# Reordering the expert blocks of a graph-attention and mixture-of-experts kernel: 27, 27 and twelve pairs instead of 33, 33 and six

## The chip, the cores and the metric
The kernel runs on one core of one Trainium2 chip. The metric is device time in microseconds (us) of one execution. The time before is the median of three runs; the profile is one further execution with its own time. Engines are named as in the profile: PE is TensorE, DVE VectorE, ACT ScalarE, POOL GpSimd, SP SyncE.

## The reference, cut to what matters
`x` holds 4096 rows of 512 floats. The first layer adds a masked attention over all rows. The second layer sends each row to 2 of 8 experts:

```python
x = x + gnn(layernorm(x), key, value, adj, Wq, bq, Wk, bk, Wv, bv, Wm, bm)
# ffn, on xn = layernorm(x)
gate = softmax(xn @ Wg + bg)
topk_vals, topk_idx = top_k(gate, 2)            # of 8 experts, then made to sum to 1
y = einsum('bsi,eoi->bseo', xn, We) + be
x = x + einsum('bso over the two chosen experts', y, gate_sparse)
```

## The kernel before, in words
The attention works tile by tile: 32 tiles of 128 rows. After a tile's attention its row `x1` is stored to the output, normalized, and written ("scattered") by POOL into a table in device memory, `slots[h]`, at a slot of each of the two experts chosen for it. Tiles 0 to 15 are half 0 (`slots[0]`, output 0), tiles 16 to 31 are half 1. Each row of the table holds the 512 values, the row number (`tok_id`) and the gate (`tok_gate`).

The expert stage follows. It consists of *blocks* of 128 table rows of one expert: `BLOCKS` is 39 for each half, so `SEQ` is 78 steps. A block that no expert needs is a spare one: its rows are dummies, whose additions are dropped. The list `OF_HALF` gives the half of each step; it is all that sets the order. The k-th block of a half is the k-th step with that half in the list. `lead` is the first `LEAD` steps (all half 0), `rest` the others. Each engine goes through the steps in this order:

- SP, `load_block(st)`: loads the 128 table rows into one of `TOKS` = 16 buffers. For half 0 and k below `TURNED` = 33 the rows have already been transposed during the attention stage and come from `turned_rows`, with a small second load for ids and gates (lines 667 and 668). For half 0 and k of 33 or more it is a DMA transpose out of `slots[0]` (lines 662 and 664). For half 1 it is one plain load out of `slots[1]` (line 660), and PE does the transposing. A load waits until the step 16 before it has been used.
- PE, `turn_block(st)` and `multiply_block(st)`: half 1 alone needs four transposes (line 1849), done `AHEAD` = 2 steps early: ahead of the matmuls of step s stands the turn of step s+2, which waits for the load of s+2. Then twelve 128x512 matmuls (lines 1666 to 1668).
- ACT and DVE, `block_hi` and `block_lo`: for half 1 they split the transposed rows into two fp16 parts, also two steps ahead. `block_lo` waits for the load and copies ids and gates for both halves.
- DVE `block_bias` (line 1616) adds the expert's bias, ACT `block_gate` (line 1095) multiplies by the gate into one of `RING` = 16 output buffers.
- POOL `add_block(st)` (line 860): an indirect DMA that adds the 128 rows of the block to the output rows named by `tok_id`. Additions of one half may touch the same row. So the addition waits for that of the nearest step of the same half 3 to 5 steps back, and for those 1 or 2 steps back only where the register `overlap` says that the blocks can share rows.

Half 1 can't be loaded as soon as the blocks start. In the loop over `lead`, the last two tiles are still being routed: DVE works out the table of half 1 in pieces after steps 12 to 16. `mark_blocks(1)`, after step 15, ends with line 1467, which sets `tables_done` to 2. POOL scatters the last two tiles after its steps 3, 4, 6 and 7. After all loads of `lead`, SP calls `pad_regions(1)`: it waits for `tables_done` to be 2 and stores eight blocks of pad rows, 257 KB each, behind the last row of each expert (line 631). It then waits for the last scatters and for the landing of these eight stores (`padded[1]`, line 654 is where its wait is shown), and only then loads the first block of half 1. SP issues all of these from one instruction stream, in order.

Of the kernel before, what the change touches and what calls it, by code (L numbers as in the profile page):

```python
# [19 lines left out]
def graph_attention_moe_kernel(nc, x, adj, keyT, valueT, Wq, bq, Wk, bk, Wv, bv, WmT, bm, Wg, bg, WeT, be, outs):  # L20
# [33 lines left out]
    DUMMY = E * REGION  # L54
    BLOCKS = (2 * NH + E * (P - 1)) // P
    SEQ = HALVES * BLOCKS
    LEAD, PAIRS = 33, 6
    WARM = 40
    AT_ONCE = 3
    WEIGHTS_AT = (0, 3, 5, 6)  # L60
# [1860 lines left out]
```

## Time and profile before

| | us |
|---|---|
| median of three runs | 1767.04 (1766.96 to 1767.41) |
| profiled execution, its own time | 1767.53 |
| span of the profiled execution | 1765.5 |
| PE busy | 1751.7 (99% of the span) |
| DVE busy | 1152.1 (65%) |
| ACT busy | 745.7 (42%) |
| POOL busy | 254.7 (14%) |
| mean granted TensorE clock | 0.998 |

The span runs from the first to the last instruction; the execution's own time is 2.0 us longer. Rows of the timeline begin with the start and the duration of an instruction in us from the span's start; the bracket at the end is how long the engine was idle before it and what ended that. A name such as L1095 is a line of the kernel. In a group for a line, the three numbers after the colon are the smallest, median and largest duration in ns. The granted clock 1.00 is 2.4 GHz and 0.50 is 1.2 GHz.

### The profile page before, as it was taken

The page shows a single profiled execution, that of the slowest core. Times are in us where ns is not written, and L with a number is a line of the kernel's source. Part 1 is how long each engine was busy: PE and PEld are TensorE (multiplying, and loading weights), DVE is VectorE, ACT ScalarE, POOL GpSimd, SP SyncE. Part 2 cuts the span into 40 slices and gives each one's busy share as a digit, 9 for nine tenths or more (in the row PEclk, how much of TensorE's full clock was granted, in tenths as well). Part 3 has the DMA queues.
Part 4 walks back from the last instruction along what each step waited for, and adds up shares of the span by engine and source line. Part 5 has one row for each costly group of instructions (what it writes and reads, how often), then busy time and mean ns, then how long its engine had stood idle before and what let it go on. Part 6 is the DMA issues. An engine that isn't in the chain of part 4 may idle for free.

```text
span 1765.5 us, 32511 instructions
## 1 busy us (share of the span) xinstructions
PE 1751.7 (99%) x8526; PEld 808.7 (46%) x8526; DVE 1152.1 (65%) x3115; ACT 745.7 (42%) x1438; POOL 254.7 (14%) x301
## 2 busy tenths in 40 slices
PE   9999999999999999999999999999999999999997
PEld 4444444444444444444444444444444444444553
DVE  6888766666666666666667766666666666454443
ACT  5666454444444444444444444333333334323432
POOL 4000000100000000000000100000000000145565
PEclk9999999999999999999999999999999999999999
DMA  8888556767676767667666688777777777999995
GB/s 263 236 230 247 175 135 153 167 161 168 165 168 160 164 165 164 160 161 166 160 155 147 172 189 185 173 177 183 174 172 172 175 177 208 231 295 238 203 161 66
DMA packets 513107, 318.77 MB, mean 181 GB/s; under 512 B 402065, under 2 KB 418449, under 8 KB 513042
## 3 DMA queue, kind: packets, MB, share of 16 engines
q1 hardware_dynamic: 475442, 258.16, 61.5%
q0 software_dynamic: 16864, 34.70, 9.6%
q10 hardware_dynamic: 20736, 25.18, 4.8%
q8 instruction: 26, 0.43, 0.1%
q14 instruction: 39, 0.32, 0.1%
HBM read 151.10 MB, written 76.37 MB: 129 GB/s over the span
## 4 chain that ended last, share of the span: by engine, by line
PE 88%; DMA 5%; DVE 3%; ACT 1%; issue 1%; SPq 1%; POOLq 0%; POOL 0%; DVEq 0%; ACTq 0%
PE ps L1666 17%; PE ps L1668 17%; PE ps L1667 17%; PE ps L1775 12%; PE ps L1776 12%; PE ps L1777 12%; DMA out<-val_region,tok_ids 3%; DMA work<-in_x 1%; PE ps L1849 1%; DVE work L1149 1%; DVE stats L1177 0%; DMA q_scratch<-work 0%; DVE key_region L1196 0%; PE ps L1685 0%; DVE work L1207 0%
## 5 line engine op out<-in xcount | busy, mean ns | idle before, releaser
L1666 PE MATMUL ps<-key_region,work 128*128 128x512 f16 (+1 forms) x1268 | 481.0, 379 | 0.4 <-DMA work<-q_scratch 0.4
L1667 PE MATMUL ps<-key_region,work 128*128 128x512 f16 (+1 forms) x1268 | 481.1, 379 | 0.0
L1668 PE MATMUL ps<-key_region,work 128*128 128x512 f16 (+1 forms) x1268 | 481.0, 379 | 0.0
L959 ACT ACTIVATE work<-work 128x512 f32<-128x512 f32 x256 | 161.2, 630 | 567.2 <-DVE work L1279 566.8
L1775 PE MATMUL ps<-val_region,work 128*128 128x512 f16 x1024 | 388.3, 379 | 0.4 <-DMA work<-work 0.4
L1777 PE MATMUL ps<-val_region,work 128*128 128x512 f16 x1024 | 388.4, 379 | 0.0
L1776 PE MATMUL ps<-val_region,work 128*128 128x512 f16 x1024 | 388.4, 379 | 0.0
L1279 DVE SCALAR_TENSOR_TENSOR work<-ps,r_cur,work 128x512 f32<-128x512 f32 x256 | 191.6, 749 | 148.6 <-PE ps L1668 135.5
L1301 DVE TENSOR_TENSOR work<-work 128x512 f16<-128x512 f32 x256 | 176.2, 689 | 72.1 <-ACT work L972 72.0
L1289 DVE CUSTOM_DVE_ANT_0 work<-work 128x512 f32<-128x512 f32 x256 | 177.2, 692 | 49.6 <-DVE work L1286 49.6
L967 ACT ACTIVATE work<-work,exp_bias 128x512 f32<-128x512 f32 x256 | 181.4, 709 | 57.3 <-DVE exp_bias L1297 54.6
L1668 PEld LDWEIGHTS ps<-key_region,work 128*128 128x128 f16 x1268 | 123.8, 98 | 149.9
L1666 PEld LDWEIGHTS ps<-key_region,work 128*128 128x128 f16 x1268 | 123.8, 98 | 146.1 <-issue 0.9
L1667 PEld LDWEIGHTS ps<-key_region,work 128*128 128x128 f16 x1268 | 123.8, 98 | 145.6
L972 ACT ACTIVATE work<-work,exp_bias 128x512 f16<-128x512 f32 x256 | 180.7, 706 | 0.0
L1286 DVE TENSOR_SCALAR work<-work 128x512 f32<-128x512 f32 x256 | 108.8, 425 | 106.8 <-ACT work L959 105.9
L1777 PEld LDWEIGHTS ps<-val_region,work 128*128 128x128 f16 x1024 | 99.9, 98 | 121.1
L1775 PEld LDWEIGHTS ps<-val_region,work 128*128 128x128 f16 x1024 | 99.7, 97 | 114.9 <-DMA work<-work 0.9
L1776 PEld LDWEIGHTS ps<-val_region,work 128*128 128x128 f16 x1024 | 99.8, 97 | 113.8
L824 POOL COPY work<-gate 128x1 f32<-128x1 f32 x62 | 14.7, 237 | 860.0 <-DVE slots_u L1410 750.9
L860 POOL DMA_INDIRECT out<-val_region,tok_ids x78 | 120.7, 1547 | 80.9 <-DMA out<-val_region,tok_ids 45.9
L1095 ACT ACTIVATE val_region<-work,tok_gates 128x512 f32<-128x512 f32 x78 | 56.3, 722 | 156.5 <-DVE work L1616 152.9
(218 smaller groups left out, 1590.4 us busy)
## 6 DMA issues: line engine op xcount, KB each, us to landing
work<-in_adj SPq DMA_DIRECT2D x256, 256.0 KB, 3.0
turned_rows<-work SPq DMA_DIRECT2D x33, 256.0 KB, 3.1
work<-in_valueT SPq DMA_DIRECT2D x8, 1024.0 KB, 5.9
work<-in_keyT SPq DMA_DIRECT2D x8, 1024.0 KB, 5.7
q_scratch<-work SPq DMA_DIRECT2D x8, 1024.0 KB, 5.3
work<-q_scratch SPq DMA_DIRECT2D x32, 256.0 KB, 2.7
work<-in_x SPq DMA_DIRECT2D x32, 256.0 KB, 3.1
work<-in_WeT ACTq DMA_DIRECT2D x64, 128.0 KB, 3.2
```

Source lines behind the costliest of these rows:

```text
L959: nc.scalar.activation(w[:, c * CW:(c + 1) * CW], s_adj[:, c % 2, :], ACT.Abs).then_inc(abs_done, 1)
L967: nc.scalar.activation(prob[:, c % 2, :], w[:, c * CW:(c + 1) * CW], ACT.Exp, bias=exp_bias[:, :], scale=1.0 / SS, accum_out=sum_part[:, c ...
L972: nc.scalar.activation(p_split[:, c, 0:CW], w[:, c * CW:(c + 1) * CW], ACT.Exp, bias=exp_bias[:, :], scale=1.0 / SS).then_inc(p_hi, 1)
L1279: nc.vector.scalar_tensor_tensor(s_adj[:, c % 2, :], s_bank(c), r_cur[:, :], adj_in[:, c % ADJ, :], ALU.add, ALU.mult).then_inc(s_read, 1)
L1289: nc.vector.tensor_tensor_reduce(out=masked, in0=s_adj[:, c % 2, :], in1=masked, scale=1.0, scalar=-3.0e38, op0=ALU.add, op1=ALU.max, accu ...
L1301: nc.vector.tensor_tensor(p_split[:, c, CW:2 * CW], prob[:, c % 2, :], p_split[:, c, 0:CW], ALU.subtract).then_inc(p_lo, 1)
L1666: nc.tensor.matmul(bank, st[0], mv[0], start=(k == 0), stop=False)
L1667: nc.tensor.matmul(bank, st[0], mv[1], start=False, stop=False)
L1668: last = nc.tensor.matmul(bank, st[1], mv[0], start=False, stop=(k == n - 1))
L1775: nc.tensor.matmul(bank, st[0], mv[0], start=first, stop=False)
L1776: nc.tensor.matmul(bank, st[0], mv[1], start=False, stop=False)
L1777: last = nc.tensor.matmul(bank, st[1], mv[0], start=False, stop=final)
```

## The change
One line: the number of blocks of half 0 at the front, and of half 1 behind them, falls from 33 to 27, and the number of alternating pairs at the end rises from 6 to 12.

```diff
-    LEAD, PAIRS = 33, 6
+    LEAD, PAIRS = 27, 12
```

`OF_HALF = [0] * LEAD + [1] * LEAD + [0, 1] * PAIRS` follows from it, and so do `lead` and `rest` in all engines' loops. Steps 0 to 26 and 66 to 77 handle the same blocks in both orders. Steps 27 to 65 differ:

| steps | before | after |
|---|---|---|
| 27 to 32 | half 0, k 27 to 32 | half 1, k 0 to 5 |
| 33 to 53 | half 1, k 0 to 20 | half 1, k 6 to 26 |
| 54 to 65 | half 1, k 21 to 32 | pairs of half 0 and half 1, k 27 to 32 |

`for st in lead[23:]` on SP, which stands ahead of `pad_regions(1)`, now loads four blocks where it loaded ten.

## Rows read from the trace of the kernel before

**Rows 1.** The page: span; busy time by engine; the chain that ended last.
```profile
span 1765.5 us, 32511 instructions
PE 1751.7 (99%) x8526; PEld 808.7 (46%) x8526; DVE 1152.1 (65%) x3115; ACT 745.7 (42%) x1438; POOL 254.7 (14%) x301
...
PE 88%; DMA 5%; DVE 3%; ACT 1%; issue 1%; SPq 1%; POOLq 0%; POOL 0%; DVEq 0%; ACTq 0%
PE ps L1666 17%; PE ps L1668 17%; PE ps L1667 17%; PE ps L1775 12%; PE ps L1776 12%; PE ps L1777 12%; DMA out<-val_region,tok_ids 3%; DMA work<-in_x 1%; PE ps L1849 1%; DVE work L1149 1%; DVE stats L1177 0%; DMA q_scratch<-work 0%; DVE key_region L1196 0%; PE ps L1685 0%; DVE work L1207 0%
```

**Rows 2.** PE by stretch: busy us, granted clock, DMA share, GB/s.
```profile
1600.00:1754.50 154.50, 154.50 (x794) 1.00 0.91 171
1757.50:1758.50 1.00, 0.00 (x0) 1.00 0.14 11
1758.50:1759.50 1.00, 0.00 (x0) 0.51 0.00 0
1760.00:1765.00 5.00, 0.00 (x0) 0.50 0.06 5
```

**Rows 3.** Timeline of all engines at the end, steps 76 and 77.
```profile
1754.97 0.38 PE L1668 MATMUL ps<-key_region,work 128*128 x1
1755.49 0.69 DVE L1616 SCALAR_TENSOR_TENSOR work<-ps,work 128x512 f32<-128x512 f32 x1 [1.90 <-PE ps L1668]
1756.22 0.72 ACT L1095 ACTIVATE val_region<-work,tok_gates 128x512 f32<-128x512 f32 x1 [1.87 <-DVE work L1616]
1758.60 1.54 POOL L860 DMA_INDIRECT out<-val_region,tok_ids  x1 [1.05 <-DMA out<-val_region,tok_ids]
```

**Rows 4.** Timeline of ACT: gating of steps 24, 25, 27, 54, 55 and 66.
```profile
1601.92 0.72 ACT L1095 ACTIVATE val_region<-work,tok_gates 128x512 f32<-128x512 f32 x1 [1.87 <-DVE work L1616]
1604.51 0.72 ACT L1095 ACTIVATE val_region<-work,tok_gates 128x512 f32<-128x512 f32 x1 [1.87 <-DVE work L1616]
...
1609.69 0.72 ACT L1095 ACTIVATE val_region<-work,tok_gates 128x512 f32<-128x512 f32 x1 [1.87 <-DVE work L1616]
...
1690.09 0.72 ACT L1095 ACTIVATE val_region<-work,tok_gates 128x512 f32<-128x512 f32 x1 [1.82 <-DVE work L1616]
...
1693.12 0.72 ACT L1095 ACTIVATE val_region<-work,tok_gates 128x512 f32<-128x512 f32 x1 [1.82 <-DVE work L1616]
...
1725.54 0.72 ACT L1095 ACTIVATE val_region<-work,tok_gates 128x512 f32<-128x512 f32 x1 [1.87 <-DVE work L1616]
```

**Rows 5.** Timeline of POOL: additions of steps 27, 54 and 66.
```profile
1633.60 1.54 POOL L860 DMA_INDIRECT out<-val_region,tok_ids  x1 [0.92 <-ACT val_region L1095]
...
1701.81 1.54 POOL L860 DMA_INDIRECT out<-val_region,tok_ids  x1 [0.38 <-DMA out<-val_region,tok_ids]
...
1727.87 1.54 POOL L860 DMA_INDIRECT out<-val_region,tok_ids  x1 [0.30 <-issue]
```

**Rows 6.** Timeline of SP: loads of steps 26, 27 and 32, pads, loads from 33.
```profile
1580.02 0.33 SPq L667 DMA_DIRECT2D val_region<-turned_rows  x1
1580.55 0.34 SPq L668 DMA_DIRECT2D val_region<-slots  x1
1581.57 0.33 SPq L667 DMA_DIRECT2D val_region<-turned_rows  x1
...
1590.58 0.34 SPq L668 DMA_DIRECT2D work<-slots  x1
1591.70 11.11 SPq L631 DMA_DIRECT2D slots<-pad_row  x8
1609.89 1.55 SPq L660 DMA_DIRECT2D work<-slots  x2
```

**Rows 7.** Timeline of DVE: the instruction that completes half 1's table.
```profile
1582.87 0.17 DVE L1467 TENSOR_SCALAR tab_expert<-tab_f 1x39 uint32<-1x39 f32 x1
```

**Rows 8.** Line 631, the pad stores, after 1590 us (half 1).
```profile
L631 SPq DMA_DIRECT2D slots<-pad_row x8: 332/337/457, 1591.7 to 1602.4; - x8
...
DMA to landing us min/median/max: 5.4/5.8/6.7
```

**Rows 9.** Line 631, the pad stores, around 1010 us (half 0).
```profile
L631 SPq DMA_DIRECT2D slots<-pad_row x8: 332/332/368, 1005.5 to 1013.5; - x8
...
DMA to landing us min/median/max: 2.8/3.2/3.8
```

**Rows 10.** Line 660, the loads of half 1's 39 blocks.
```profile
DMA to landing us min/median/max: 3.8/5.3/6.9
```

**Rows 11.** All engines by stretch: last three columns clock, DMA share, GB/s.
```profile
1003.00:1014.00 11.00, 11.00 (x54) 5.03 (x53) 7.34 (x24) 7.46 (x17) 1.68 (x4) 1.00 0.68 240
1583.00:1594.00 11.00, 11.00 (x53) 4.97 (x52) 7.64 (x36) 3.61 (x5) 7.56 (x5) 1.00 0.96 223
1592.00:1603.00 11.00, 11.00 (x52) 4.98 (x51) 4.08 (x16) 4.26 (x6) 6.68 (x5) 1.00 1.06 250
```

**Rows 12.** Timeline of PE: last matmul of step 24, first of 25.
```profile
1600.67 0.38 PE L1668 MATMUL ps<-key_region,val_region 128*128 x1
1600.88 0.38 PE L1666 MATMUL ps<-key_region,val_region 128*128 x1
```

**Rows 13.** Timeline of PE: turn of step 33, ahead of step 31.
```profile
1616.20 0.38 PE L1668 MATMUL ps<-key_region,val_region 128*128 x1
1616.42 0.60 PE L1849 MATMUL ps<-ident,work 128*128 128x128 f32 x4
1616.86 0.38 PE L1666 MATMUL ps<-key_region,val_region 128*128 x1
```

## The prediction
> **What bounds the kernel now.** I read the page first: PE is busy 99% of the span and holds 88% of the chain that ended last [rows 1]. The reader should see that no other engine comes near it as a total. So a change of order can only pay or cost where PE waits, or after PE's last matmul. The table by stretch comes second: from 1600.00 to 1754.50 PE is busy for the whole 154.50 us at clock 1.00 [rows 2], so none of this stretch is waiting. The end comes third. The last matmul starts at 1754.97; DVE, ACT and POOL follow at 1755.49, 1756.22 and 1758.60, and the span ends at 1765.5 [rows 1, 3]. That tail of 10.5 us behind PE is one block's way through three engines and one accumulating DMA. POOL's start is 1.66 us behind ACT's end (1756.22 + 0.72 = 1756.94).
>
> **How far POOL is behind.** The order could matter for the accumulation, which must keep additions of one half apart. I take the lag as POOL's start minus ACT's end of the same step [rows 4, 5]: step 27, 1633.60 - 1610.41 = 23.2 us; step 54, 1701.81 - 1690.81 = 11.0; step 66, 1727.87 - 1726.26 = 1.6. So the backlog is gone when the common last twelve steps start, and at step 77 the lag is what the hand-over alone takes.
>
> **The change part by part.**
>
> *PE's own work* is the same: 39 blocks with transposes, 39 without. A step without takes 2.59 us (1604.51 - 1601.92), one with takes 3.03 (1693.12 - 1690.09) [rows 4]; the four transposes take the 0.44 us from 1616.42 to 1616.86 [rows 13]. Sum of the reorder: 0.
>
> *The end* is the same from step 66 on, if POOL's backlog is still gone by then. After the change steps 27 to 53 each take PE 3.03 us, so POOL gains earlier. Before, between steps 27 and 54 it gained 12.2 us. In that stretch six of the steps moved at 2.59; with 27 steps at 3.03 the gain should be about 6 x 0.44 = 2.6 us more, leaving about 8.4 at step 54. Between steps 54 and 66 it gained 9.4 us with additions all of one half, ACT at 35.45 us for twelve steps and POOL at 26.06. In pairs PE takes 12 x 2.81 = 33.7 us; POOL at the same 26.1 gains 7.6, leaving 0.8, less than the hand-over. An addition in a pair has a distance of four steps to the one that it must wait for, instead of three, so I don't expect POOL slower there. Cost or gain at the end: 0, and at worst about 2 us, should additions in pairs be no quicker than PE (then about 8 us would remain at 66; the last twelve steps before did hold, but not reduce, a lag near 1.7). I take 0, since both trends point to the backlog being gone.
>
> *SP's order* is what costs. The first load of half 1 is now that of step 27 and not of 33, so PE wants it six blocks earlier. But what it waits for does not move six blocks forward. I follow SP:
>
> 1. The last load of `lead` is now that of step 26, issued at 1580.55, done at 1580.89 [rows 6]. Before, six further loads ran until 1590.92.
> 2. `pad_regions(1)` first waits for the table, which DVE completes at 1582.87 + 0.17 = 1583.04 [rows 7]. DVE's position (after step 15) is unchanged. Before, this wait cost nothing, as SP came 8 us later; now it costs 2.15.
> 3. From the end of the previous load to the first pad store: 1591.70 - 1590.92 = 0.78 [rows 6]. The first pad store is then issued at 1583.8.
> 4. First to last pad store: 10.7 us before (1591.7 to 1602.4), 8.0 us in the first half's set [rows 8, 9]. The DMA queues were 1.06 busy then and 0.68 in the other case; the new stretch from 1583 shows 0.96 with six loads of 256 KB in it that the pads replace [rows 11]. I take 10.0: last store at 1593.8.
> 5. Landing of the last: 6.7 before, the others 5.4 to 6.7, and 2.8 to 3.8 in the first half's set [rows 8, 9]. I take 6.0: 1599.8.
> 6. From that landing to the first load of half 1: before, the last pad had landed at 1602.4 + 6.7 = 1609.1, and the load was issued at 1609.89 [rows 6, 8]: 0.8. The load is issued at 1600.6.
> 7. Landing of this load: 5.3, between 3.8 and 6.9 [rows 10]. Rows are there at 1605.9.
>
> PE wants them at 1600.88: there the matmuls of step 25 begin, and the turn of step 27 now stands ahead of them [rows 12]. **So PE waits 5.0 us**. Before, the turn of step 33 ran at 1616.42, right behind a matmul that started at 1616.20 [rows 13], 6.5 us behind the issue of its load at 1609.89: there the landing was just covered. The same cover is 0.3 us after the change.
> With all durations from the slower rows the rows are there at 1583.8 + 10.7 + 6.7 + 0.8 + 6.9 = 1608.9, and PE waits 8.0. With those of the quicker rows (8.0, 2.8, 3.8) the load is there at 1599.2, and PE waits 0.
>
> What is queued behind the wait: on PE the matmuls of steps 25 and 26, whose rows have long been loaded; on DVE `block_lo` of step 27 stands ahead of `block_bias` of step 25 in the same way. All of it moves with PE. Once step 27 is there, no second wait follows: the next load was issued within 1.55 us of the first [rows 6], PE takes 3.03 per step. Nothing gives the time back: behind it PE is the bound in every row, and POOL's lag only shrinks.
>
> *The clock.* After PE's last matmul the granted clock stayed 1.00 until 1758.5 and was 0.51 in the next us, 0.50 after 1760 [rows 2]: some 3 us of an idle PE were enough. A wait of 5 us can do the same, and the first matmuls behind it then run at 1.2 GHz. For how long, no row shows, as PE never idles in this kernel before its end. At half the clock a step of 2.59 takes 5.18. I estimate one such step, 2.6 us; the ends are 0 (the clock does not fall) and two steps, 5.2.
> The Trainium skill, page "TensorE: Matmul & The Clock Gate", section "Part 1: The HAM clock gate", says the same in kind: an idle array falls back to the lower clock, and sustained work lifts it again; the fall is in this trace, the rise is not.
>
> *A rule that speaks against it.* The pad stores here took 5.4 to 6.7 us to land, the loads 5.3 [rows 8, 10]. The Trainium skill, page "DMA: Bandwidth & Descriptors", section "Anatomy of one DMA — SWDGE (gpsimd) path", fits one DMA as about 2.0 us and its bytes at 436 GB/s, an estimate of 2.6 us for 257 KB. With it in steps 5 and 7 the rows would be there at 1593.8 + 2.6 + 0.8 + 2.6 = 1599.8 and PE would not wait. The fit is of the software path and of a DMA alone; the rows of this stretch, where the queues are full, decide against it.
>
> **The sum.** 5.0 for the wait and 2.6 for the clock: 7.6 us on the profiled execution, 1767.53 to 1775.1; on the median 1767.04 + 7.6 = 1774.6.
>
> **The rivals.**
> - *A wait without the clock's fall.* The same wait of 3.5 to 5.5 us, no slow matmuls: 1770.5 to 1772.5. For it: the idle time is not much over what the end of the trace shows before the fall. Against: it is over it.
> - *The pads are quick and the load is covered: no change.* With rows 9 in place of rows 8, and a load at 3.8, the landing at 1599.2 beats 1600.88, and the time is 1767.0, up to 1770. For it: the six loads that shared the queues are gone. Against: POOL's additions and eight pads are what filled them from 1592 to 1603, and they are there again.
> - *Faster: the accumulation is what ends last, and the longer stretch of pairs relieves it.* For it: accumulating DMAs make up 3% of the chain, some 50 us [rows 1], and POOL is 23 us behind at step 27. If the last addition were held up by an earlier one, more distance between additions of one half could take up to about 1 us off the tail, 1766. It decides only if PE's wait is under that gain. Against: the lag at step 77 is the bare hand-over, 1.66, so there is nothing left to relieve.
> - *POOL does not catch up in pairs.* The backlog of about 8 us at step 54 stays, partly hidden by PE's own 7.6 us delay (during which POOL works on): at most 2 us more, 1777.
>
> **How the numbers follow.** Wait with the clock's fall 0.55 (1774.6, its own range 1771.5 to 1779); without it 0.25; covered 0.12; faster 0.03; POOL behind 0.05. A measurement of this kernel can tell about 0.2%, 3.5 us, from no change: 1770.6 is the upper edge. Part of the second case lies under it, so the chances are faster 0.03, within 0.2% 0.15, slower 0.82. The range of eight in ten goes from 1769.5 to 1778.5.
>
> **What would show it right or wrong.** The changed trace should show: the first pad store near 1583.8, with SP released by DVE's line 1467; the first load on line 660 near 1600.6; a gap on PE of about 5 us ahead of the first transposes, in front of step 25; a granted clock near 0.5 for a few us behind it; POOL's lag at step 66 about 1.7 and the same 10.5 us tail. If PE shows no gap there, steps 4 to 7 are wrong. If the gap is there and the time is not longer, then PE was not the bound behind it. If the gap sits elsewhere (in the pairs, on a load), I have missed an order on SP.

## The result, and the profile after

The changed kernel took 1774.02 us in the median of seven runs (1772.14 to 1782.12), the kernel before 1767.30 (1766.96 to 1767.91). The ratio is 1.0042, with a 95% interval of 1.0033 to 1.0051: 6.7 us slower. The forecast was 1774.6. The profiled execution took 1772.14 us, the lowest of the seven; its span is 1770.4, 4.9 us over the 1765.5 of before [rows 1].

SP's timeline of the changed kernel, to be laid beside [rows 6]. It shows the last load of `lead` (step 26), the eight pad stores, and the first load of half 1:

```profile
1580.05 0.34 SPq L668 DMA_DIRECT2D val_region<-slots  x1
1582.53 10.79 SPq L631 DMA_DIRECT2D slots<-pad_row  x8
1599.32 0.36 SPq L660 DMA_DIRECT2D val_region<-slots  x1
```

Six loads are gone between the first two rows. Yet the pads start only 9.2 us earlier (1591.70 to 1582.53), while the want of PE for the first load of half 1 moves forward by 15.5 us, from step 31 to step 25 (1616.42 and 1600.88 in the trace of before). What SP waited for in that stretch (us in total, times, longest) comes next: first the pads' landing, then the table of half 1, which was no wait at all before.

```profile
SPq L654 <- DMA slots<-pad_row: 5.2, 1, 5.2
SPq L630 <- DVE tab_expert L1467: 1.1, 1, 1.1
```

PE's timeline shows what this does. The first row is the last matmul of step 24; in [rows 12] the next matmul stood 0.21 us behind it.

```profile
1599.90 0.38 PE L1668 MATMUL ps<-key_region,val_region 128*128 x1
1603.55 0.66 PE L1849 MATMUL ps<-ident,val_region 128*128 128x128 f32 x4 [3.27 <-DMA val_region<-slots]
1604.53 0.41 PE L1666 MATMUL ps<-key_region,val_region 128*128 x1 [0.32 <-issue]
1604.75 0.62 PE L1667 MATMUL ps<-key_region,val_region 128*128 x1
1605.16 0.63 PE L1668 MATMUL ps<-key_region,val_region 128*128 x1
...
1607.72 0.61 PE L1668 MATMUL ps<-key_region,val_region 128*128 x1
1608.15 0.40 PE L1666 MATMUL ps<-key_region,val_region 128*128 x1
...
1608.81 0.60 PE L1849 MATMUL ps<-ident,val_region 128*128 128x128 f32 x4
```

PE idles 3.27 us on a load. Then its matmuls follow each other at 0.43 us where they had 0.22, and go back to 0.22 from 1608.15. The granted clock of the same stretch says why (each row: its length, PE's busy us and count of instructions, clock, busy share of the DMA engines, GB/s):

```profile
1602.00:1603.00 1.00, 0.00 (x0) 1.00 1.01 310
1604.00:1605.00 1.00, 0.68 (x4) 0.88 1.11 228
1605.00:1606.00 1.00, 1.00 (x3) 0.50 1.09 340
1607.00:1608.00 1.00, 1.00 (x4) 0.50 0.79 193
1608.00:1609.00 1.00, 1.00 (x6) 0.92 1.05 213
```

It falls to 1.2 GHz at 1604.8, when PE is already at work again, and is back at 2.4 GHz at 1608.2, some 3.4 us later.

**The accounts.** I use three terms for any execution. The first is where step 24 ends (the start of its last matmul and 0.22 us), against 1600.88 of before: that is work ahead of the first load of half 1. The second is the wait: from there to the first matmul of step 25, less the 0.44 us that its transposes always take. The third is what the steps just behind it cost over their 2.59 us. For the profiled execution: 1600.12 - 1600.88 = -0.8; 1604.53 - 0.44 - 1600.12 = 4.0; and 1608.81 - 1604.53 - 2.59 = 1.7. The sum is 4.9, the whole difference of the spans. Nothing is lost or gained behind step 26. The tail is the old one: last matmul at 1759.87, end at 1770.4, 10.5 us, with POOL's last addition 1.66 us behind ACT as in [rows 3].

```profile
1759.87 0.38 PE L1668 MATMUL ps<-key_region,work 128*128 x1
...
1763.50 1.54 POOL L860 DMA_INDIRECT out<-val_region,tok_ids  x1 [1.04 <-DMA out<-val_region,tok_ids]
```

### The profile page after: what moved, and what is told of

Same layout as the page of the kernel before. It is cut to its first block, busy times and chain, and to the rows that moved or that the text cites. A ratio compares the mean times of both kernels' runs of the same rounds, so it can differ in the third digit from the quotient of the medians.

```text
span 1770.4 us, 32499 instructions
## 1 busy us (share of the span) xinstructions
PE 1753.4 (99%) x8526; PEld 810.6 (46%) x8526; DVE 1153.0 (65%) x3115; ACT 746.0 (42%) x1438; POOL 255.7 (14%) x301
## 4 chain that ended last, share of the span: by engine, by line
PE 90%; DMA 5%; issue 1%; DVE 1%; SPq 1%; ACT 1%; POOL 0%; POOLq 0%; DVEq 0%; ACTq 0%
PE ps L1666 17%; PE ps L1667 17%; PE ps L1668 17%; PE ps L1775 12%; PE ps L1776 12%; PE ps L1777 12%; DMA out<-val_region,tok_ids 4%; PE ps L1849 0%; DVE work L1616 0%; PE ps L1685 0%; PE ps L1687 0%; PE ps L1686 0%; POOL out L860 0%; SPq L630 0%; DMA work<-work 0%
```

## The experiments

The theory is that PE waits for the first load of half 1, which waits for the pad stores, and that the clock then falls. The first rival is that the alternating pairs cost by themselves. The second is that the clock's fall is not on the path. The runs were made on three occasions; each is compared with the kernel before on the same chip. The ledger is at the end.

### The changed kernel again (e1, and e10 on a third occasion)

No edit.

> The changed kernel once more, to see the wait and the clock in a second execution. Theory (wait for the pad stores, then the clock): one gap on PE ahead of the first transposes, 3 to 8 us long, the clock at 0.5 for some 3 to 4 us behind it, and nothing else; the spread of the times (1772 to 1782 us so far) is the spread of the gap and of the clock's fall. Rival (the pairs): the gap is the same in all executions and the rest of the spread is lost behind step 54, as POOL's lag or a wait on a load.

> The changed kernel on the same chip as e8 and e9, to compare with. Theory: 1772 to 1775, a wait of 2 to 4 us and about 3.4 us at the lower clock.

Measured: 1774.04 us (1770.76 to 1775.25), before 1767.82, ratio 1.0030 [1.0020, 1.0040]; and 1775.20 (1770.87 to 1777.25), before 1768.12, ratio 1.0038 [1.0026, 1.0050]. PE in the second of these (e10):

```profile
1601.40 0.38 PE L1668 MATMUL ps<-key_region,val_region 128*128 x1
1607.22 1.12 PE L1849 MATMUL ps<-ident,val_region 128*128 128x128 f32 x4 [5.44 <-DMA val_region<-slots]
1608.17 0.60 PE L1666 MATMUL ps<-key_region,val_region 128*128 x1
```

PE idles 5.44 us here and the clock falls during it: even the transposes are slow. In e1 it idles 1.91 us, and the clock falls all the same:

```profile
1606.59 0.66 PE L1849 MATMUL ps<-ident,val_region 128*128 128x128 f32 x4 [1.91 <-DMA val_region<-slots]
```

So there is one gap in each, as the theory has it, but e1 missed my range for it (3 to 8 us), and e10 missed the 2 to 4 us that I expected there. And in e1 most of the delay lies ahead of the gap: step 24 ends at 1604.53, 3.6 us later than in the profile of before. One place is a pause of 2.0 us at 1566, in steps that both orders have. I had not expected the start of the gap to move. DVE's table moves with it (line 1467 at 1585.64 in e1, 1583.59 in e10, 1581.34 in the first profile), and so does the issue of the first load (1603.56, 1602.02, 1599.32). The gap of e1 is short because that load landed in 3.0 us, against 4.2 in the first profile.

### 30, 30 and nine pairs (e2)

```diff
-    LEAD, PAIRS = 27, 12
+    LEAD, PAIRS = 30, 9
```

> 30, 30 and nine pairs. Theory: PE wants the rows three steps later (3 x 2.59 = 7.8 us), SP starts the pad stores about 3 us later than with 27, so the rows are there some 3 us before PE wants them: no gap, 1767.3 us, same as with 33. Rival (pairs cost by themselves): half of the six added pairs cost half of the 6.7 us, about 1770.6.

Measured: 1768.53 us (1766.87 to 1773.44), before 1767.82, ratio 1.0006 [0.9996, 1.0015]; span 1765.9. The first load of half 1 is issued at 1602.92, and PE runs through:

```profile
1608.77 0.38 PE L1668 MATMUL ps<-key_region,val_region 128*128 x1
1608.98 0.60 PE L1849 MATMUL ps<-ident,val_region 128*128 128x128 f32 x4
1609.42 0.38 PE L1666 MATMUL ps<-key_region,val_region 128*128 x1
```

There is no gap and no measurable loss, with three more pairs than before. A cost of pairs in proportion (1.0019) lies outside the interval. The cover, the time from the issue of the first load to the moment PE wants it, is 6.1 us; with 27 it was 0.8.

### 24, 24 and fifteen pairs (e3)

```diff
-    LEAD, PAIRS = 27, 12
+    LEAD, PAIRS = 24, 15
```

> 24, 24 and fifteen pairs. Theory: PE wants the rows 7.8 us earlier than with 27, but SP can't start the pads earlier, since it waits for the table: the gap is 3.5 + 7.8 = about 11 us, and the clock falls with 2 to 4 us more: 1780 to 1783. Rival (pairs cost by themselves, in proportion): 9 added pairs at 6.7/6 each: 1777.4, with a gap on PE no longer than with 27.

Measured: 1780.67 us (1779.99 to 1783.46), ratio 1.0076 [1.0061, 1.0090]. SP's waits and PE's timeline in this kernel:

```profile
SPq L630 <- DVE tab_expert L1467: 6.6, 1, 6.6
SPq L654 <- DMA slots<-pad_row: 5.5, 1, 5.5
```
```profile
1592.65 0.38 PE L1668 MATMUL ps<-key_region,val_region 128*128 x1
1603.76 1.11 PE L1849 MATMUL ps<-ident,val_region 128*128 128x128 f32 x4 [10.73 <-DMA val_region<-slots]
1604.77 0.60 PE L1666 MATMUL ps<-key_region,val_region 128*128 x1
```

PE came 7.3 us earlier than with 27, and got its rows 0.2 us later. All that it gained was turned into waiting, because SP now stood 6.6 us before the table. This is the plainest reading of the theory: the time at which the rows are there is set by the table and the pads, and not by the order.

### Extra matmuls that fill the gap (e4 with 14, e9 with 7)

```diff
             for st in lead:
+                if st.first + AHEAD == LEAD:
+                    for _ in range(FILL):
+                        nc.tensor.matmul(ps[:, 4, :], ones_half[:, :], ones_half[:, 0:1].to_broadcast([P, 512]), start=True, stop=True)
                 turn_block(st.ahead())
```

> The changed kernel with 14 extra 128x512 matmuls of no use in front of the transposes that wait (14 x 0.216 = 3.0 us, inside the gap of 3.65). Theory: the gap is filled, the clock stays at 1.00, and the time falls by the slow matmuls' cost, some 1.7 us, to about 1772.3 in the median (1770.4 where the execution is like the one profiled). Rival (the clock costs nothing that ends on the path, all is the wait): no change, or up to 1 us longer where the gap would have been shorter.

> The changed kernel with 7 extra matmuls of no use ahead of the waiting transposes (1.5 us) instead of 14. Theory: they end well before the rows land, so they can't delay PE; the engine is then idle for 2 us instead of 3.5, the clock stays at 1.00, and the time is 1 to 1.7 us under that of the changed kernel on the same chip. Rival: the restart behind the wait grows as it did with 14 (1.07 us of issue), and eats it: equal within 0.5 us.

Measured: e4 1773.53 us in the median of five executions (1771.41 to 1776.27), ratio 1.0035 [1.0022, 1.0048]; a sixth took 2311.42 us at a mean granted clock of 0.75, was not profiled and is left out here; e9 1774.74 (1773.29 to 1778.33), ratio 1.0044 [1.0031, 1.0057]. The profile of e9:

```profile
1602.98 1.69 PE L1877 MATMUL ps<-ones_half 128*128 128x512 f16 x7
1606.26 0.66 PE L1850 MATMUL ps<-ident,val_region 128*128 128x128 f32 x4 [1.59 <-DMA val_region<-slots]
1607.33 0.39 PE L1667 MATMUL ps<-key_region,val_region 128*128 x1 [0.41 <-issue]
...
1609.93 0.60 PE L1850 MATMUL ps<-ident,val_region 128*128 128x128 f32 x4
```

Behind the gap the twelve matmuls take 2.60 us, full speed, and in e4 it is the same (1605.45 to 1608.05). The clock is 1.00 throughout in both, and the third term of the accounts is 0 where it was 1.7. That is seen in the traces. In the times it is not: both medians lie 0.5 us under that of the changed kernel (1774.04 and 1775.20 on the same occasions), within the spread. In e4 the restart took 1.07 us of issue against 0.32, which eats nearly half of the gain; the rival of e9 expected that again, but there it took only 0.41. So this is a miss for my numbers. What the slow matmuls cost is shown in the traces in which the clock fell, and not by the times. Nor is it shown that the extra matmuls kept the clock up: in e8 below it stayed at 1.00 behind 2.3 us of idle time without them.

### The pads of half 1 stored during the attention stage (e5, with 33 and six pairs as e6)

```diff
+    FIRST, LAST = 2, 7
...
-            with sp.Fori(2, TH + 2) as t:
+            with sp.Fori(2, 2 + E) as t:
+                attend_io(t, 0)
+                for j in range(FIRST, LAST):
+                    sp.dma_start(slots[1][bass.ds(t * (REGION * P) + (j - 2 * REGION) * P, P), :], pad_row[:, :]).then_inc(padded[1], 16)
+            with sp.Fori(2 + E, TH + 2) as t:
                 attend_io(t, 0)
...
-            pad_regions(1)
+            sp.wait_ge(tables_done, 2)
...
-            sp.wait_ge(padded[1], 16 * E)
+            sp.wait_ge(padded[1], 16 * E * (LAST - FIRST))
...
+            pool.wait_ge(padded[1], 16 * E * (LAST - FIRST))
```

POOL and SP wait for the 40 early stores ahead of half 1's scatters and loads. The fixed positions cover counts of 256 to 768 rows per expert, so this form is no general one.

> 27, 27 and twelve pairs, but the pad rows of half 1 are stored during the attention stage (five blocks for each expert's region, two to six, in tiles 2 to 9), so that nothing of the pad stores stands between the table and the first load. Theory: SP loads step 27 right behind the table or the last scatter, at 1583 to 1590 us, the rows are there by 1596, PE has no gap, 1767.3 us (plus what the earlier stores may cost the attention stage, which the next run shows). Rival (the pairs cost by themselves): the gap goes and 1772 to 1774 stays.

> The same early pad stores with 33, 33 and six pairs: the control. Theory: 1767.3 us, equal to e5 within 0.1%. If the early stores cost the attention stage anything, it shows here and in e5 alike. Rival (the pairs help, and the wait only hid it): e5 is faster than this one by 0.5 us or more.

Measured: e5 1769.01 us, ratio 1.0002 [0.9994, 1.0011]; e6 1768.83 us, ratio 1.0006 [0.9994, 1.0018]; before 1768.35. SP in e5, then PE around the first turn of half 1:

```profile
SPq L659 <- DMA slots<-val_region,slots_last: 4.4, 1, 4.4
```
```profile
1604.39 0.38 PE L1674 MATMUL ps<-key_region,val_region 128*128 x1
1604.61 0.60 PE L1855 MATMUL ps<-ident,val_region 128*128 128x128 f32 x4
1605.04 0.38 PE L1672 MATMUL ps<-key_region,val_region 128*128 x1
```

With the pads off the way, SP waits only for the last scatter, issues the first load at 1590.05, and the gap is gone. Twelve pairs and six pairs then take the same time (1769.01 and 1768.83 us), and both intervals hold the time of before. This is the run that parts the theory from the first rival: the pairs by themselves neither cost nor gain anything measurable.

### DVE's table earlier (e7)

```diff
                     count_blocks(1)
-                if st.first == 13:
                     sum_blocks(1)
-                if st.first == 14:
+                if st.first == 13:
                     spread_blocks(1)
-                if st.first == 15:
                     mark_blocks(1)
```

> 27, 27 and twelve pairs, with DVE's table of half 1 worked out behind steps 12 and 13 instead of 12 to 15. Theory: SP is then held by its own loads (that of step 26 ends at 1580.4) and starts the pads about 1.5 us earlier, so the gap is 1.5 to 2 us shorter; with a gap near 2 us the clock does not fall: 1769 to 1770.5. Rival: the DMA queues and not the table set when the pads land: gap and time as in the changed kernel, 1772 to 1774.

Measured: 1774.13 us (1770.07 to 1775.18), before 1768.35, ratio 1.0023 [1.0011, 1.0035]. SP in this kernel:

```profile
1583.23 0.34 SPq L668 DMA_DIRECT2D val_region<-slots  x1
1584.35 10.73 SPq L631 DMA_DIRECT2D slots<-pad_row  x8
1601.67 6.01 SPq L660 DMA_DIRECT2D val_region<-slots  x5
```

SP no longer waits for the table; the pads follow the load at once. But that load came at 1583.23 in this execution, 3.2 us later than in the changed kernel's first profile, and nothing was won. The wait for the table was only 1 to 2.3 us in the three profiles of the changed kernel, and SP's own loads are right behind it. The fair partner is e1, which issued its load of step 26 at nearly the same time (1583.14). Against e1, the early table brought the pads 2.2 us forward (1586.56 to 1584.35) and the first load of half 1 by 1.9 us (1603.56 to 1601.67). PE got its rows at the same time all the same, as the landing took 4.8 us where e1 had 3.0:

```profile
1606.51 0.66 PE L1847 MATMUL ps<-ident,val_region 128*128 128x128 f32 x4 [2.21 <-DMA val_region<-slots]
```

The three copies of the changed kernel had 3.0, 4.2 and 5.2 us, so one profile can't say whether the fuller queues or chance took the gain. The clock fell behind 2.2 us of idle time, where I had expected it to stay. The expected gain is not shown. The ratio is lower than the changed kernel's on other occasions, but the intervals overlap.

### The pads issued from two queues (e8)

```diff
-                for e in range(E):
+                for e in range(E // 2 if h else E):
...
                 block_gate(st)
+                if st.first == 16:
+                    act.wait_ge(tables_done, 2)
+                    for e in range(E // 2, E):
+                        at = act.value_load(pad_at[0:1, 1, e:e + 1], min_val=0, max_val=(DUMMY - 1) * P)
+                        nc.scalar.dma_start(slots[1][bass.ds(at, P), :], pad_row[:, :]).then_inc(padded[1], 16)
```

> 27, 27 and twelve pairs; the pad stores of experts 4 to 7 of half 1 are issued by ACT behind its step 16 (where it idles from 1584 to 1588, as DVE works on the spans), those of experts 0 to 3 by SP. Theory: SP's four take some 5 us instead of 10.5, ACT's four end at about 1589, the last lands by 1595, the load is issued near 1596 and the rows are there near 1600.5: a gap of 0 to 1 us, the clock stays at 1.00, 1767.3 to 1769 us. Rival (the DMA queues are full and set the landing, not the issue one after another): eight stores land no earlier than 1598, the gap stays near 3 us and the time at 1772 to 1774.

Measured: 1774.68 us (1773.08 to 1780.17), ratio 1.0046 [1.0033, 1.0059], no better than e10. SP, what it waited for, and ACT:

```profile
1586.26 4.30 SPq L631 DMA_DIRECT2D slots<-pad_row  x4
1601.83 5.92 SPq L660 DMA_DIRECT2D val_region<-slots  x5
```
```profile
SPq L654 <- DMA slots<-pad_row: 10.4, 1, 10.4
```
```profile
1588.12 6.20 ACTq L1110 DMA_DIRECT2D slots<-pad_row  x4
```

SP was done 6.2 to 6.5 us sooner than with eight (4.30 against 10.52 to 10.79 in the changed kernel's profiles), and waited 5 us longer. ACT began at 1588.12, as its step 16 ended only at 1587.66, and needed 6.20 us for four stores; the last, issued at 1594.0, landed when SP's wait ended at 1601.0, 7 us later. So neither side of my expectation is clean: the last pad was issued 2.7 us sooner than the last of eight from 1586.26 would have been (10.5 us behind, as in the changed kernel), and 1.5 of this was lost to a landing of 7.0 instead of 5.5 us. That full queues slow the landing fits, but is not shown by one profile. I estimate that at a landing of 5.5 us a gap of about 1 us would have been left of the 2.3, by ACT's late start. It stays open how much a better place would save.

### The ledger

| profiled execution | step 24 or its like ends, against before | wait | steps behind it | sum | span less 1765.5 |
|---|---|---|---|---|---|
| changed, first | -0.8 | 4.0 | 1.7 | 4.9 | 4.9 |
| changed, e1 | 3.6 | 2.6 | 1.7 | 7.9 | 7.8 |
| changed, e10 | 0.7 | 6.1 | 0.9 | 7.7 | 7.7 |
| e3, 24 | -0.2 | 11.5 | 1.6 | 12.9 | 13.0 |
| e4, 14 matmuls | -0.8 | 5.0 | 0.0 | 4.1 | 4.1 |
| e9, 7 matmuls | 2.1 | 3.9 | 0.0 | 6.0 | 5.9 |
| e7, early table | 3.3 | 2.9 | 1.7 | 7.9 | 7.9 |
| e8, two queues | 2.6 | 3.0 | 0.9 | 6.5 | 6.6 |
| e2, 30 | 0.3 | 0 | 0 | 0.3 | 0.4 |
| e5, early pads, 27 | 3.7 | 0 | 0 | 3.7 | 3.7 |
| e6, early pads, 33 | 4.3 | 0 | 0 | 4.3 | 4.3 |

The rows with a gap are worked out as above, and the sums from unrounded terms; for e3 the reference is three steps of 2.59 us before 1600.88. In the last three rows PE does not wait at the first turn of half 1, and the first term is read from ACT's gating of step 24 (1601.92 before [rows 4]). In e4 and e9 the extra matmuls count into the wait. The sums meet the spans within 0.1 us, so behind the restart no kernel with a gap lost anything more. In e10 part of the slow clock lies within the wait. In e8 the third term is no clock, which stayed at 1.00: it spans two steps, as the turn of step 28 waited once more, and one matmul waited for DVE.

The last two rows show something that the runs with a gap hide. ACT gates step 24 at 1605.64 in e5 and 1606.19 in e6:

```profile
1606.19 0.72 ACT L1101 ACTIVATE val_region<-work,tok_gates 128x512 f32<-128x512 f32 x1 [1.87 <-DVE work L1622]
```

That is 3.7 and 4.3 us later than before, with no gap, and in e6 in the old order of steps. So a late start needs neither the gap nor the new order. Both kernels have the early pad stores, though, so these two profiles do not show how often the kernel before starts late.

## Why the prediction was right

The mechanism and its place held. That the median came out within 1 us is in part luck, as the last part of this section says. Step by step:

- *PE is the bound, and nothing gives the time back.* Right: the ledger closes, and in the three profiles of the changed kernel no later wait of PE appears.
- *SP's steps 1 and 2.* Right in kind: the last load ended at 1580.4 (1580.9 expected), and a wait for the table appeared. It was 1.1 us and not 2.2, as DVE was 1.5 us earlier in this execution; in e1 it was 2.3.
- *Step 3.* From the table to the first pad 1.0 us instead of 0.8; the first store at 1582.5, expected 1583.8.
- *Step 4.* 10.5 us from first to last store (1582.5 to 1593.0); I had taken 10.0 between 8.0 and 10.7. The slower row of the same kernel was the right one.
- *Step 5.* The last pad landed 5.5 us behind its issue (SP's wait ended at 1598.5); expected 6.0, and 5.4 to 6.7 in [rows 8].
- *Steps 6 and 7.* 0.8 us, as before. The landing up to PE's start was 4.2 us instead of 5.3; 3.0 and 5.2 in e1 and e10. The rows were there at 1603.55 where I expected 1605.9, and the 2.35 us between are mostly an earlier table (1.5) and this landing (1.1).
- *The wait.* Expected 5.0; measured 4.0, with 0.3 to 0.5 us in it for restarting that I had not counted; 2.6 and 6.1 in the other two. PE's want, taken as 1600.88, came at 1600.1, 1601.6 and 1604.5 in the three profiles.
- *The clock.* Taken as 2.6 us between 0 and 5.2; it cost 1.7. This term was too large by half: the fall came late, so one slow step is not slow from end to end. The Trainium skill, page "TensorE: Matmul & The Clock Gate", section "Part 1: The HAM clock gate", says that the unit watches activity in a free-running window and that the number of slow matmuls varies from run to run. The traces agree as far as the variation goes. The clock fell behind idle times of 1.9 and 2.2 us in e1 and e7, and stayed at 1.00 after 2.3 us in e8.
- *The end.* POOL's lag at step 66 was 1.67 us, as before. At step 54 I expected some 8 us; it was 1.0. The step of my sum that failed is the backlog of 23 us at step 27, taken over from before. It was 18.7 at step 24 and 12.0 at step 25, so the wait let POOL catch up; but in e5, which has no wait, it was 15.2 at step 27 and 1.0 at step 54 too. With 30 (e2) 7.9 us were left at step 54. This cost nothing, as the lag at step 66 was the same.
- *The rule that spoke against it.* The Trainium skill, page "DMA: Bandwidth & Descriptors", section "Anatomy of one DMA — SWDGE (gpsimd) path", would have given landings of 2.6 us by its fit for one DMA on the software path (an estimate). The eight pad stores, issued by SP, took 3.5 to 5.9, median 5.2, at a DMA share of 1.02. The rows decide against using the fit here.

In the profiled execution 7.6 us were expected and 4.9 measured, the median moved by 6.7, and two further profiles show 7.8 and 7.7. So the median came out close, partly because an effect I had not thought of, the later start of the gap in some executions, stood where I had put too much for the clock. How much of that later start belongs to the change is open. It lies ahead of step 25, in steps that are the same in both orders, it is there in e5 and e6 without a gap, and the kernel before also spread more on the later occasions (1766.67 to 1770.42 with e1, 1767.09 to 1773.15 with e5) than on the first; but it was profiled only once. Why single executions reached 1782 us stays open too, as none of these was profiled.

No experiment points to an order faster than before. Where the gap is absent (e2, e5, e6), PE waits for nothing behind step 24, and the interval of the time holds that of before.

## What to carry to other kernels

When a stage is moved forward in the order, look for what must be ready for it, and follow that chain on the queue that issues it with its own earliest start; here the want moved by 16.3 us (1616.42 to 1600.12) and the issue of the load by 10.6 (1609.89 to 1599.32), and the difference ate all but 0.8 us of a cover of 6.5. A cover is read from the trace as the time from the issue of a transfer to the moment its user comes to it. It is not used up evenly. From 33 to 30 it fell only from 6.5 to 6.1 us, as SP had fewer loads to issue ahead of the pads and moved forward too. Once SP stood at the table, nothing moved with it: from 27 to 24 PE's want came 7.3 us earlier and its rows no earlier at all. Price the restart and the clock beside the idle time itself: 3.3 us of idle cost 5.7 here.

## What the runs showed of the hardware

- The clock can fall after PE has started again: idle from 1600.3 to 1603.55, full clock until 1604.8, half until 1608.2. After idle times near 2 us it fell in two profiles (1.9 us in e1, 2.2 in e7) and stayed up in one (2.3 us in e8).
- With seven or fourteen matmuls of no use within the gap the clock was at 2.4 GHz throughout, in one profile each; they did not shorten the median beyond its spread, and e8 had the same clock without them.
- Behind the wait and its transposes, PE's next matmul came 0.3 to 1.1 us late with "issue" as the reason in six of eight profiles (0.32 in the first, 1.07 in e4); in e3 and e10, where the transposes ran at the lower clock, no such pause shows. What causes it is open.
- The way from issue to landing of one and the same load differed between copies of one kernel: 4.2, 3.0 and 5.2 us.
